# The end of a six-layer decoder: the last seven steps in an order of their own

### Which function is being tuned?

```python
def ffn_layer(x, g, bln, W1, b1, W2, b2):
    mu = x.mean(-1, keepdims=True)
    var = ((x - mu) ** 2).mean(-1, keepdims=True)
    xn = (x - mu) / jnp.sqrt(var + 1e-05) * g + bln
    hg = xn @ W1 + b1
    a, gate = jnp.split(hg, 2, -1)
    return a * jax.nn.gelu(gate, approximate=False) @ W2 + b2
for i in range(DEPTH):
    x = attn_layer(shift_tokens(x), Wqkv[i], q_scale[i], k_scale[i], Wo[i]) + x
    x = ffn_layer(shift_tokens(x), ln_g[i], ln_b[i], W1[i], b1[i], W2[i], b2[i]) + x
...
x = x + decoder_layers(x)
```

### Which lines change?

The loop over steps ends at step 96 (ENDING = ALL + 1) instead of step 102 on TensorE, ScalarE and VectorE; SyncE keeps its loop. What the loop did in steps 97 to 102 and at the end of the pipeline is written out as a list of calls for each engine, each list in its own order, and the pairs of banks of these products are planned anew. A tile's six hidden products go to one pair of banks, the values in one bank and the gates in the other, with one semaphore for all of them. The bodies of the loop become functions (scale_norm, normalise, centre, add_out and so on) that do what stood there before.

```diff
+        ENDING = ALL + 1
...
-        for t in range(STEPS):
+        for t in range(ENDING):
...
+        for key, n in ((("oT", ALL - 2), 2), (("pT", ALL - 1), 0), (("mean", WHOLE + 1), 1), (("o", ALL - 1), 0),
+                       (("wo", WHOLE + 2), 2), (("oT", ALL - 1), 3), (("var", WHOLE + 1), 1), (("h", WHOLE, 0), 0),
+                       (("wo", WHOLE + 3), 2), (("y", WHOLE - 1), 3), (("mean", WHOLE + 2), 1),
+                       (("var", WHOLE + 2), 1), (("h", WHOLE + 1, 0), 3), (("mean", WHOLE + 3), 1), (("y", WHOLE), 2),
+                       (("var", WHOLE + 3), 1), (("y", WHOLE + 1), 2), (("h", WHOLE + 2, 0), 0), (("x", WHOLE - 1), 2),
+                       (("h", WHOLE + 3, 0), 3), (("y", WHOLE + 2), 1), (("x", WHOLE), 2), (("y", WHOLE + 3), 1),
+                       (("x", WHOLE + 1), 2), (("x", WHOLE + 2), 0), (("x", WHOLE + 3), 2)):
+            plan(key, n)
...
+                def hidden_tile(u):
+
+                    _, first, cols = span(u)
+                    pe.wait_ge(xg_ready, u + 1)
+                    take(pe, "h", u, 0)
+                    for c, (a, n) in enumerate(HC):
+                        for s in range(2):
+                            w = w1_sb[:, s * HIDDEN + a:s * HIDDEN + a + n]
+                            m = nc.tensor.matmul(slot("h", u, 0)[0:n, s, c * P:c * P + cols], w, xg[:, first:first + cols],
+                                                 start=True, stop=True)
+                    m.then_inc(filled("h", u, 0), 1)
...
+                turn_out(ALL - 2)
+                turn_probs(ALL - 1)
+                mean(WHOLE + 1)
+                values(ALL - 1)
+                project_out(WHOLE + 2)
+                turn_out(ALL - 1)
+                variance(WHOLE + 1)
+                hidden_tile(WHOLE)
+                project_out(WHOLE + 3)
+                project_ffn(WHOLE - 1)
+                mean(WHOLE + 2)
+                variance(WHOLE + 2)
+                hidden_tile(WHOLE + 1)
+                mean(WHOLE + 3)
+                project_ffn(WHOLE)
+                variance(WHOLE + 3)
+                project_ffn(WHOLE + 1)
+                hidden_tile(WHOLE + 2)
+                turn_back(WHOLE - 1)
+                hidden_tile(WHOLE + 3)
+                project_ffn(WHOLE + 2)
+                turn_back(WHOLE)
+                project_ffn(WHOLE + 3)
+                turn_back(WHOLE + 1)
+                turn_back(WHOLE + 2)
+                turn_back(WHOLE + 3)
...
+                copy_out(ALL - 2)
+                scale_norm(WHOLE)
+                copy_probs(ALL - 1)
+                square_norm(WHOLE + 1)
+                copy_out(ALL - 1)
+                inverse_deviation(WHOLE + 1)
+                scale_norm(WHOLE + 1)
+                square_norm(WHOLE + 2)
+                inverse_deviation(WHOLE + 2)
+                scale_norm(WHOLE + 2)
+                gelu_tile(WHOLE)
+                gelu_tile(WHOLE + 1)
+                nc.scalar.preload_act_table_set(LN_EXP)
+                square_norm(WHOLE + 3)
+                inverse_deviation(WHOLE + 3)
+                scale_norm(WHOLE + 3)
+                gelu_tile(WHOLE + 2)
+                take_turned(WHOLE - 1)
+                gelu_tile(WHOLE + 3)
+                for u in range(WHOLE, WHOLE + TILES):
+                    take_turned(u)
...
+                sums(ALL - 1)
+                normalise(WHOLE)
+                centre(WHOLE + 1)
+                scale_out(ALL - 1)
+                add_out(WHOLE + 2)
+                normalise(WHOLE + 1)
+                add_out(WHOLE + 3)
+                add_ffn(WHOLE - 1)
+                centre(WHOLE + 2)
+                normalise(WHOLE + 2)
+                gate_tile(WHOLE)
+                gate_tile(WHOLE + 1)
+                centre(WHOLE + 3)
+                add_ffn(WHOLE)
+                normalise(WHOLE + 3)
+                add_ffn(WHOLE + 1)
+                gate_tile(WHOLE + 2)
+                gate_tile(WHOLE + 3)
+                add_ffn(WHOLE + 2)
+                add_ffn(WHOLE + 3)
```

More of the change, by code:

```diff
@@ L1544, in turn_back, with mean, variance @@
                     m.then_inc(filled("x", u), 1)
-                for t in range(STEPS):
+                def hidden_tile(u):
[8 more added lines that the diff above has]
+                    m.then_inc(filled("h", u, 0), 1)
+                def mean(u):
+                    moment("mean", xf_ready, 32 * (u + 1), u)
+                def variance(u):
+                    moment("var", fsquared, u + 1, u)
+                for t in range(ENDING):
                     b_wo, b_norm, b_hid, b_y = pieces(t)
@@ L1655, in gelu, with scale_norm, square_norm, inverse_deviation @@
                                          bias=vec[0:n, V_B1 + 3 + c:V_B1 + 4 + c]).then_inc(gelu_ready, 1)
-                for t in range(STEPS):
+                def scale_norm(u):
+                    _, a, n = span(u)
+                    act.wait_ge(xn_ready, u + 1)
+                    if opens(u):
+                        act.wait_ge(vec_ld, 16 * (u // BATCH + 1))
+                    nc.scalar.activation(xg[:, a:a + n], xg[:, a:a + n], ACT.Identity, scale=vec[:, V_G:V_G + 1],
+                                         bias=vec[:, V_B:V_B + 1]).then_inc(xg_ready, 1)
+                def square_norm(u):
+                    _, a, n = span(u)
+                    wait_free(act, "mean", u)
+                    nc.scalar.activation(xf[:, a:a + n], cen[:, a:a + n], ACT.Square).then_inc(fsquared, 1)
+                def inverse_deviation(u):
+                    _, a, n = span(u)
+                    wait_full(act, "var", u)
+                    nc.scalar.activation(rstd[:, a:a + n], slot("var", u)[:, 0, 0:n], ACT.Ln, bias=eps)\
+                        .then_inc(emptied("var", u), 1)
+                    wait_free(act, "var", u)
+                    nc.scalar.activation(rstd[:, a:a + n], rstd[:, a:a + n], ACT.Exp, scale=-0.5).then_inc(rstd_ready, 1)
+                def gelu_tile(u):
+                    _, first, cols = span(u)
+                    wait_full(act, "h", u, 0)
+                    wait_full(act, "y", WHOLE - 1)
+                    for c, (_, n) in enumerate(HC):
+                        nc.scalar.activation(gel[0:n, c, first:first + cols], slot("h", u, 0)[0:n, 1, c * P:c * P + cols],
+                                             ACT.Gelu, bias=vec[0:n, V_B1 + 3 + c:V_B1 + 4 + c]).then_inc(gelu_ready, 1)
+                def take_turned(u):
+                    b, a, n = span(u)
+                    wait_full(act, "x", u)
+                    if b % BATCH >= 2:
+                        act.wait_ge(stored[b % BATCH - 2], 16)
+                    nc.scalar.activation(tok[:, b % 2, a // P:(a + n) // P],
+                                         slot("x", u)[:, 0, 0:n].rearrange("p (i d) -> p i d", d=P),
+                                         ACT.Copy).then_inc(emptied("x", u), 1)
+                for t in range(ENDING):
                     _, b_norm, b_hid, _ = pieces(t)
@@ L1672, in _ @@
                     if b_hid is not None:
[L1673 to L1678, removed]
+                        scale_norm(b_hid)
                     if b_norm is not None:
-                        _, a, n = span(b_norm)
-                        wait_free(act, "mean", b_norm)
-                        nc.scalar.activation(xf[:, a:a + n], cen[:, a:a + n], ACT.Square).then_inc(fsquared, 1)
+                        square_norm(b_norm)
                     if has(t):
@@ L1689, in _ @@
                     if b_norm is not None:
[L1690 to L1696, removed]
+                        inverse_deviation(b_norm)
                     if b_hid is not None:
@@ L1797, in gate, with normalise, centre @@
                         .then_inc(emptied("h", u, c), 1)
-                for t in range(STEPS):
+                def normalise(u):
+                    _, a, n = span(u)
+                    dve.wait_ge(rstd_ready, u + 1)
+                    if u >= 1:
+                        wait_full(dve, "h", min(u, WHOLE) - 1, len(HC) - 1)
+                    nc.vector.tensor_tensor(xg[:, a:a + n], cen[:, a:a + n], rstd[:, a:a + n], ALU.mult)\
+                        .then_inc(xn_ready, 1)
+                def centre(u):
+                    _, a, n = span(u)
+                    wait_full(dve, "mean", u)
+                    if u >= 1:
+                        wait_full(dve, "var", min(u, WHOLE) - 1)
+                        dve.wait_ge(xn_ready, min(u, WHOLE))
+                    nc.vector.tensor_tensor(cen[:, a:a + n], xf[:, a:a + n], slot("mean", u)[:, 0, 0:n],
+                                            ALU.subtract).then_inc(emptied("mean", u), 1)
@@ new lines, in add_out, with add_ffn @@
+                def add_out(u):
+                    b, a, n = span(u)
+                    tokens = xT[:, b % BATCH, PAD + a:PAD + a + n]
+                    wait_full(dve, "wo", u)
```

(28 more changed lines are left out.)

### Where does the old version spend its time?

One profiled execution on the slowest core, in us unless ns is written; L12 is line 12 of the kernel. 1 busy time (PEld: TensorE's weight loads), 2 busy tenths in 40 slices (PEclk: granted clock), 3 DMA queues, 4 the chain that ended last, 5 costly groups with the idle time before them and its releaser, 6 DMA issues.

```text
span 2070.8 us, 47295 instructions
## 1 busy us (share of the span) xinstructions
PE 1946.3 (94%) x19198; PEld 1175.1 (57%) x19198; DVE 1516.5 (73%) x1744; ACT 1312.1 (63%) x1870; POOL 1012.5 (49%) x727
## 2 busy tenths in 40 slices
PE   6787888799999999999999999999999999999996
PEld 3121135366666666666666666666666666666665
DVE  4897446687778777877787777777787778777852
ACT  3387744476667666766676667666676667666755
POOL 6200123565556555655565655555555555555530
PEclk9799899899999999999999999999999999999997
DMA  3331010254333443334443435443444334443430
GB/s 120 45 77 26 12 39 6 80 136 104 101 100 101 124 122 101 94 100 128 125 103 98 108 101 137 110 107 92 108 128 129 90 91 111 113 111 83 114 95 14
DMA packets 106072, 195.91 MB, mean 95 GB/s; under 512 B 14432, under 2 KB 34912, under 8 KB 105600
## 3 DMA queue, kind: packets, MB, share of 16 engines
q1 hardware_dynamic: 105856, 192.88, 36.2%
HBM read 124.81 MB, written 54.79 MB: 87 GB/s over the span
## 4 chain that ended last, share of the span: by engine, by line
PE 78%; ACT 2%; issue 1%; POOL 1%; DVE 0%; ACTq 0%; POOLq 0%
PE ps L1414 16%; PE ps L1489 9%; PE ps L1444 9%; PE ps L1466 8%; PE ps L1500 8%; PE ps L1423 8%; PE ps L1521 6%; PE ps L1477 4%; PE ps L1454 4%; PE ps L1533 3%; PE ps L1439 2%; ACT l_v_tok L1586 1%; PE ps L1508 1%; POOL l_rot L1387 0%; ACT L1700 0%
## 5 line engine op out<-in xcount | busy, mean ns | idle before, releaser
L1387 POOL TENSOR_TENSOR l_rot<-l_rot,l_rot_s 128x1024 f32<-128x1024 f32 x192 | 455.2, 2371 | 1.0 <-DVE l_rot_s L1744 1.0
L1376 POOL COPY l_kb<-l_kb 128x512 f32<-128x512 f32 x95 | 63.1, 664 | 685.5 <-ACT l_kb L1620 685.5
L1390 POOL TENSOR_TENSOR l_rot<-l_rot,l_norms 128x1024 f32<-128x1024 f32 x192 | 365.2, 1902 | 15.0
L1732 DVE TENSOR_TENSOR l_rot<-ps,l_tab_c 128x1024 f32<-128x1024 f32 x192 | 234.9, 1224 | 165.5 <-ACT l_sq L1594 165.5
L1594 ACT ACTIVATE l_sq<-ps 128x1024 f32<-128x1024 f32 x192 | 196.8, 1025 | 206.5 <-PE ps L1414 204.0
L1744 DVE TENSOR_TENSOR l_rot_s<-ps,l_tab_s 128x512 f32<-128x512 f32 x384 | 245.5, 681 | 0.0
L1723 DVE TENSOR_REDUCE l_norms<-l_sq 128x16 f32<-128x1024 f32 x192 | 232.1, 1209 | 0.0
L1414 PE MATMUL ps<-l_wqkv,xsT 128*128 128x512 f32 x384 | 187.1, 611 | 16.9 <-ACT l_v_tok L1586 14.5
L1620 ACT ACTIVATE l_kb<-ps 64x1024 f32<-64x1024 f32 x192 | 195.7, 1019 | 1.1
L1466 PE MATMUL ps<-l_vb,l_pT 128*32 128x128 f32 x6144 | 188.0, 273 | 2.8 <-issue 1.4
L1603 ACT ACTIVATE l_norms<-l_norms 128x16 f32<-128x16 f32 x192 | 41.5, 216 | 233.1 <-POOL l_norms L1384 233.1
(11 more groups left out here) (171 smaller groups left out, 3198.1 us busy)
## 6 DMA issues: line engine op xcount, KB each, us to landing
l_vb<-v_scratch SPq DMA_DIRECT2D x336, 256.0 KB, 4.6
v_scratch<-l_v_tok SPq DMA_DIRECT2D x96, 512.0 KB, 4.9
l_vb<-v_scratch SPq DMA_DIRECT2D x48, 192.0 KB, 3.2
xsT<-xT SPq DMA_DIRECT2D x48, 135.8 KB, 2.5
l_xf<-xT SPq DMA_DIRECT2D x46, 128.0 KB, 2.3
stack<-scratch SPq DMA_DIRECT2D x72, 64.0 KB
l_wqkv_odd<-wqkv SPq DMA_DIRECT2D x9, 512.0 KB, 6.2
scratch<-parts SPq DMA_DIRECT2D x12, 256.0 KB, 2.6
```

The lines of the kernel that those rows point to most:

```text
L1387: nc.gpsimd.tensor_tensor(rot[:, t % 2, n], rot[:, t % 2, n], rot_s[:, n], ALU.add).then_inc(added, 1)
L1390: nc.gpsimd.tensor_tensor(rot[:, t % 2, n], rot[:, t % 2, n], norms[:, t % 2, n, :, None].broadcast_to([P, HEADS, DH]), ALU.mult).then_inc ...
L1732: nc.vector.tensor_tensor(rot[:, t % 2, 1 - r], slot(name, t).rearrange("p n (h d) -> p (n h) d", d=DH), tab_c[:, 1 - r, t % TILES, None, ...
```

### How long did it take before?

| | before |
|---|---|
| median of three runs | 2069.38 us |
| the three runs | 2057.55, 2069.38, 2073.07 us |
| the profiled execution's own time | 2072.66 us |
| its span in the profile | 2070.8 us |
| TensorE busy | 1946.3 us (94%) |
| VectorE busy | 1516.5 us (73%) |
| ScalarE busy | 1312.1 us (63%) |
| GpSimd busy | 1012.5 us (49%) |

### Did it help?

Change in run time: -0.49%.

| | before | after |
|---|---|---|
| median (20 runs each) | 2064.56 us | 2055.74 us |
| lowest to highest | 2057.55 to 2077.14 us | 2045.00 to 2070.32 us |
| ratio after to before | | 0.9951, 95% interval 0.9935 to 0.9968 |
| profiled execution, its span | 2072.66, 2070.8 us | 2049.17, 2047.3 us |

The change makes the kernel faster by about 10 us (7 to 13 by the interval), half a per cent.

What follows compares the result with a forecast made beforehand. The prediction took the tail to be bound by a chain of short hops between engines. Savings of 3.2, 1.9, 1.6 and 2.5 us against 0.6 us lost gave about 8.5 us less: 2061 us, between 2051 and 2068.

Steps and rivals of the forecast that it cites:

- That the tail is bound by hops, not by work: In the last 48 us of 2071, a chain of short hops between engines bounds the kernel; TensorE busy 10.33 of 15 us.
- Three table loads off the chain, 3.2 us: On the last tiles' chain, three activation table loads of 1.28, 0.62 and 1.28 us should go, together 3.2 us.
- Three hops over the addition, 1.6 us: In the last tiles, hidden products with their own banks skip the wait for VectorE's addition: three hops at 0.54 us, 1.6 us.
- The rest of the two waits on the copies out, 1.9 us: Output products' two waits on copies out, 1.92 us each, less the table loads in them, give 1.9 us.
- the waits of neighbouring tiles filled with each other's products, an estimated 2.5 us: In the tail, moments and hidden products of neighbouring tiles run inside each other's waits, saving an estimated 2.5 us.
- The norm ahead of the last probabilities, 0.6 us lost: Scaling a norm, 0.48 us, now precedes the copy of the last probabilities, costing about 0.6 us.
- The step that failed is the clock: TensorE's slow clock stays in part behind the third tile's moments, so hidden products there keep taking 2.90 us.
- The strongest other way: TensorE stands behind late values, variances and Gelus, six hidden products free their gate together; tail grows some 4 us, to 2073 us.

### Why was the prediction right?

The forecast was 2061 us and within 1% of before, from a sum of 8.5 us taken off the last 48 us; measured were 2055.74 us and a ratio of 0.9951 (0.9935 to 0.9968). The forecast is 5.3 us too long, and 4.8 us of that is its starting point: it went out from 2069.38 us, the median of three runs, where twenty runs gave 2064.56.

The main cause is the shorter chain of hops in the last steps: fewer waits of one engine for another, and fewer table loads among them. The tail, the stretch from the first transposes of the rewritten part to the last copy out, fell from 47.92 to 34.16 us in the traces. With TensorE's clock held at 1.00 by extra products in its gaps, the old order took 41.48 us and the new one 32.99 us, so 8.5 us of the 13.8 do not depend on the clock. The other 5.3 us are clock: the old order lost 6.4 us to the lower level, the new one 1.2 us. How the 8.5 us divide is shown only in part: the loads and their waits make some 3.8 us, the banks by themselves none, and the order's share is what is left.

- That the tail is bound by hops, not by work, held: TensorE idled 15.9 us in it before and 9.9 us after (47.92 less 32.05, 34.16 less 24.27).
- Three table loads off the chain, 3.2 us: right. Loads took 5.74 us of the chain before and 2.56 us after, 3.18 us less. With each tile's own loads put back, five in all, the tail grew by 5.65 us, 1.86 of it TensorE's busy time at a lower clock and 3.8 the loads and their waits. The Trainium skill (ScalarE: Activation LUTs, What ACT_TABLE_LOAD costs) puts a load at about 1283 ns, which the trace agrees with, and the whole switch of sets at about 2.66 us with a drain, which it does not: the first Gelu started 0.01 us after its load ended (2030.86 + 1.28, then 2032.15 us), and the next load 0.02 us after the Gelus (2032.15 + 1.63, then 2033.80 us).
- Three hops over the addition, 1.6 us, by banks of a tile's own: too large as a gain by itself. With the banks alone changed a tile took 6.82 instead of 7.20 us, 1.1 us for three, and TensorE's idle time in the tail stayed at 15.8 us. What the hidden product gained by starting early, the Gelus lost by waiting for all six products. In the new order the banks serve otherwise: two tiles' products can stand side by side.
- The rest of the two waits on the copies out, 1.9 us, and the waits of neighbouring tiles filled with each other's products, an estimated 2.5 us: no run separates them. In the trace after no output product waits for a copy out any more, where two waited 1.92 us each; but the first tile's now waits 2.67 us for its gated Gelus, and the last one's 0.93 us for an addition.
- The norm ahead of the last probabilities, 0.6 us lost: the copy started 3.66 us into the tail instead of 3.11, so 0.55 us.
- The step that failed is the clock. The prediction kept the last tiles' hidden products at 2.90 us, since TensorE still waits for the third tile's moments. That wait is there, 1.89 us, but the hidden product behind it took 1.49 us, at the full clock. The clock did fall later, after a wait of 2.67 us ahead of the first tile's output product and one of 1.06 us ahead of the last tile's second moment, but only for three groups of products; of the last two hidden products one took 2.15 us and the other 1.49 us. The granted clock of the tail was 0.95 instead of 0.77, and 5.3 us of gain were missing in the sum.
- The strongest other way, that a fixed order would make TensorE stand behind late values and Gelus, did not come about: its longest wait in the tail became 2.67 us instead of 2.03, but the waits are fewer: 9.9 us in all instead of 15.9.

That the sum of 8.5 us is also the gain at the held clock is partly luck. Its terms are waits of TensorE, and those fell by 6.0 us in the traces (15.9 to 9.9); the term for the banks gave nothing by itself, and two terms stand untested. Between the medians the time fell by 8.8 us (10 by the ratio), between the two profiled executions the tail by 13.8 us. One trace for each kernel can't say how often the tail loses its clock; that stays open. With extra products in both orders the ratios to before differed by 0.0035, or 7.2 us, near the 8.5 us of the traces, but the intervals of the two (0.9961 to 1.0010 and 0.9928 to 0.9973) overlap.

### What carries over to other kernels?

When the pipeline runs out, the loop's order is no longer the right one: write the last steps by the chain of each remaining tile, and put work that needs the same activation table side by side. To price such a change, cut the rewritten stretch out of both traces and count its two gains apart, hops and clock; cheap products in TensorE's gaps hold the clock and show each, if they fit the gaps. Freeing a buffer helps only if the next wait behind it is not as long.

### What did the runs show of the hardware?

- TensorE's clock came back inside the tail: after the change 12 records of a hidden product took 2.15 us and the next 12, under a microsecond later, 1.49 us. In the kernel before it fell between an output product of 0.91 us and the hidden product behind it, was back for the moments that followed, and fell again ahead of the next output product, to stay at the lower level for the last 18 us:

```profile
2042.23 0.91 PE L1533 MATMUL ps<-l_gel,l_w 128*128 128x128 f32 x6 [0.55 <-ACT l_rstd L1692]
...
2043.67 2.90 PE L1521 MATMUL ps<-l_xg,l_w 128*128 128x128 f32 x12 [0.54 <-DVE xT L1844]
...
2047.10 0.39 PE L1508 MATMUL ps<-l_xf,cst 128*128 128x128 f32 x2
...
2049.51 0.49 PE L1508 MATMUL ps<-l_xf,cst 128*128 128x128 f32 x2 [2.03 <-ACT l_xf L1682]
...
2050.55 1.62 PE L1533 MATMUL ps<-l_gel,l_w 128*128 128x128 f32 x6 [0.55 <-ACT l_rstd L1692]
```

No wait of TensorE in that tail was longer than 2.03 us, and none ahead of the first fall longer than 1.54 us, both shorter than the 2.67 us after. The length of the longest wait alone does not tell which kernel keeps the clock. The Trainium skill (TensorE: Matmul & The Clock Gate, What's actually happening) gives two levels, 1.2 and 2.4 GHz. The traces agree: the granted clock was 0.50 in the last 16 us before, half of the 1.00 in the tails with extra products.
- Three Gelus of one tile took 0.87 us when all their products were ready, and 1.25 us when each waited for its own products and the clock was full (old order, clock held). So 0.38 us of the waiting for all six products comes back.
- One extra fp32 product of 128x128 is two records in the trace: 7 of them were 14 records in 1.73 us.
